# NNMF convolution block on eight cores: input laid out on the host, weights spread for four groups at once, first h a power of two, head in another order

**Profiler page.** One profiled execution on the slowest core, in us unless ns is written; L12 is line 12 of the kernel. 1 busy time (PEld: TensorE's weight loads), 2 busy tenths in 40 slices (PEclk: granted clock), 3 DMA queues, 4 the chain that ended last, 5 costly groups with the idle time before them and its releaser, 6 DMA issues.

```text
span 950.8 us, 16881 instructions; the slowest of 8 cores (943.8 to 950.8 us)
## 1 busy us (share of the span) xinstructions
PE 887.0 (93%) x6376; PEld 427.6 (45%) x6376; DVE 651.1 (68%) x1339; ACT 565.0 (59%) x1085; POOL 503.8 (53%) x526
## 2 busy tenths in 40 slices
PE   3999999999999999999999999999999999999587
PEld 1444444444544444454444445445444444544234
DVE  8668667766876766677686677768767667776621
ACT  4657557656755755675575566557557556755252
POOL 8137556555655655565565566557556555654000
PEclk9999999999999999999999999999999999999798
DMA  4022223112211311221231122123113112212242
GB/s 67 1 51 67 54 56 86 49 46 58 63 44 44 75 47 40 64 56 45 51 74 39 42 69 52 45 55 74 35 42 75 47 38 67 56 43 52 77 140 71
DMA packets 67890, 53.65 MB, mean 56 GB/s; under 512 B 26608, under 2 KB 67712, under 8 KB 67808
## 3 DMA queue, kind: packets, MB, share of 16 engines
q1 hardware_dynamic: 61920, 51.01, 21.9%
q10 hardware_dynamic: 5504, 1.20, 0.6%
q0 software_dynamic: 384, 0.35, 0.3%
HBM read 5.20 MB, written 4.42 MB: 10 GB/s over the span
## 4 chain that ended last, share of the span: by engine, by line
PE 76%; DVE 12%; ACT 5%; DMA 3%; POOL 2%; issue 1%; SPq 0%; DVEq 0%; ACTq 0%
PE ps L486 39%; PE ps L456 24%; PE ps L493 4%; PE ps L495 4%; DVE h L915 3%; PE ps L443 2%; POOL xseed L392 2%; ACT norm L612 2%; DMA r_odd<-r_even 2%; ACT norm L615 2%; DVE ps L912 1%; DVE ps L909 1%; DVE h_odd L921 1%; DMA n_scratch<-xn 1%; PE ps L597 1%
## 5 line engine op out<-in xcount | busy, mean ns | idle before, releaser
L486 PE MATMUL ps<-r_even,wt_c 128*64 128x448 f32 (+1 forms) x1200 | 405.7, 493 | 3.4 <-DMA r_odd<-r_even 1.7
L486 PE MATMUL ps<-r_odd,wt_c 128*64 128x448 f32 (+1 forms) x1200 | 405.7, 493 | 0.0
L456 PE MATMUL ps<-h_odd,wt_t 128*64 128x448 f16 (+1 forms) x1800 | 337.5, 345 | 23.7 <-DVE h_odd L925 22.8
L456 PE MATMUL ps<-h_even,wt_t 128*64 128x448 f16 (+1 forms) x1800 | 337.4, 345 | 0.0
L392 POOL TENSOR_TENSOR xseed<-xn,seed 128x448 f32<-128x448 f32 (+1 forms) x200 | 212.0, 1088 | 113.7 <-ACT seed L674 85.1
L456 PEld LDWEIGHTS ps<-h_odd,wt_t 128*64 128x64 f16 x1800 | 192.0, 109 | 167.5 <-DVE h_odd L925 33.2
L486 PEld LDWEIGHTS ps<-r_even,wt_c 128*64 128x64 f32 x1200 | 160.4, 136 | 219.4 <-issue 133.6
L408 POOL TENSOR_TENSOR h_even<-h,h_even 128x448 f16<-128x448 f32 (+1 forms) x192 | 171.2, 902 | 51.0 <-ACT h_even L694 44.3
L456 PEld LDWEIGHTS ps<-h_even,wt_t 128*64 128x64 f16 x1800 | 192.1, 109 | 0.0
L903 DVE TENSOR_TENSOR h<-h,ps 128x336 f32<-128x336 f32 (+1 forms) x200 | 109.5, 558 | 87.6 <-PE ps L486 83.8
L486 PEld LDWEIGHTS ps<-r_odd,wt_c 128*64 128x64 f32 x1200 | 160.6, 136 | 12.5 <-issue 12.5
(11 more groups left out here) (81 smaller groups left out, 624.5 us busy)
## 6 DMA issues: line engine op xcount, KB each, us to landing
r_odd<-r_even SPq DMA_DIRECT2D x100, 116.0 KB, 2.2
h_odd<-h_even SPq DMA_DIRECT2D x192, 60.0 KB, 2.0
r_odd<-r_even SPq DMA_DIRECT2D x100, 101.5 KB, 2.2
h_odd<-h_even SPq DMA_DIRECT2D x192, 45.0 KB, 2.0
x_res<-in_x_dram SPq DMA_DIRECT2D x16, 73.5 KB
y_scratch<-h SPq DMA_DIRECT2D x1, 896.0 KB, 4.2
n_scratch<-xn SPq DMA_DIRECT2D x1, 896.0 KB, 4.2
m_n<-n_scratch SPq DMA_DIRECT2D x4, 168.0 KB
```

The costliest lines, as they stand in the source:

```text
L456: last = pe.matmul(dst[tile:tile + 64], wt_t[:, w_part, g, kx, :, :] .rearrange("p a b -> p (a b)"), src[:, g, h_part, a:e, col:col + W], ...
L486: last = pe.matmul(dst[tile:tile + 64], wt_c[:, g, kx, :, :].rearrange("p a b -> p (a b)"), src[:, g, a:e, kx:kx + W], start=kx == 0, stop ...
```

**Starting point.**

| | us |
|---|---|
| time, median of two runs | 952.73 (952.69 to 952.77) |
| the profiled execution's own time | 952.64 |
| its span, first to last instruction, slowest core (core 7) | 950.8 |
| spans of the eight cores | 943.8 to 950.8 |
| PE busy | 887.0 (93%) |
| DVE busy | 651.1 (68%) |
| ACT busy | 565.0 (59%) |
| POOL busy | 503.8 (53%) |

**Reference program.**

```python
def nnmf_conv2d(x, weight):            # padding 1, 4 groups, 25 iterations
    w = abs(weight);  w = w / (w.sum(axis=(1, 2, 3)) + EPS)
    x = x / (x.sum(axis=1) + EPS)
    h = full((N, 96, 56, 56), 1 / 96)
    for i in range(25):
        recon = conv_transpose2d(h, w, padding, groups)
        ratio = x / (recon + EPS)
        h = h * conv2d(ratio, w, padding, groups)
        h = h / (h.sum(axis=1) + EPS)
    return h

x_norm = layernorm_cf(x, ln1_w, ln1_b)            # over channels
x = x + nnmf_conv2d(relu(x_norm), w_nnmf)
h = layernorm_last(transpose(x), ln2_w, ln2_b)
x = transpose(x) + gelu(h @ w1 + b1) @ w2 + b2    # 96 -> 384 -> 96
return transpose(x)
```

**Patch.**

- **Inputs.** The host lays x out twice, as `x_shifted` (128, 4, 15, 56) and `x_phases` (128, 4, 14, 56), with the unused partitions and edge rows as zeros; the weights as `w_taps` (128, 4 x 9 x 32), all four groups side by side and the same in each quadrant; the parameters of the layer normalisations as (128, 4, 4). SP loads strip A in four DMAs (one a group, 448 floats on each of 128 partitions), ACT issues `w_taps` and then strip B. The memsets of xn, w_raw, ln_par and x_res and the waits for them go. `x_mean` waits plane by plane. x_res comes in one DMA in iteration 0.
- **Weights.** Each quadrant holds all four groups, so the steps work on 1,152 elements for each partition, and the spreading is six operations of 32 x 384 each: high part on ACT, low part on DVE (`low_weights`), `wt_c` on DVE (`conv_weights`, behind a transpose). The temporaries lie in `m_hid` and `h`, which are unused then. Pool clears `wt_t` and `wt_c`.
- **First h.** h starts as 2^8 for every element, exact in float16, so the low part of h is not used in iteration 0: `transposed_first` has six steps for nine, and the first product scales the convolution by a constant. The EPS of iteration 0 is scaled to fit.
- **Order.** PE: both means, both variances, then weights and h, A0, A1, x_sum(A), the wait for x_scaled, A2, A3, B0, B1, x_sum(B), the second wait, B2, B3. DVE and ACT as in the diff. The clearing of the edges of r moves from DVE's start to behind scale B, that of the columns of h from Pool to DVE.

```diff
@@ inputs
-                    queue.dma_start(xn[Q * q:Q * q + CG, g, a:e, :], x_q[j, :, g, a - first:e - first])\
-                        .then_inc(signal, 16)
+        def load_x(queue, s):
+            for g in range(GROUPS):
+                queue.dma_start(xn[:, g, r_slots(s), :], x_shifted[:, g, r_slots(s), :]).then_inc(xn_in[s][g], 16)
@@ sync
-            load_x(sp, A, range(GROUPS), xn_in_a)
-            load_x(sp, B, SP_GROUPS, xn_in_b_sp)
+            load_x(sp, A)
+            sp.dma_start(ln_par[:, :, :], ln_params[:, :, :]).then_inc(ln_par_in, 16)
...
-                if it < 4:
-                    load_residual(it)
+                if it == 0:
+                    sp.dma_start(x_res[:, :, :, :], x_phases[:, :, :, :]).then_inc(x_res_in, 16)
@@ gpsimd
-            for part, value in enumerate(h_first_pairs):
-                pool.memset(even[:, :, part, 0:SLOTS, inner], value)
-                last = pool.memset(odd[:, :, part, 1:SLOTS, inner], value)
+            for g in range(GROUPS):
+                pool.memset(even[:, g, 0, 0:SLOTS, inner], h_fill_pair)
+                last = pool.memset(odd[:, g, 0, 1:SLOTS, inner], h_fill_pair)
             last.then_inc(h_filled, 1)
-            pool.memset(h[:, :, :, :], h_first).then_inc(h_set, 1)
-            pool.memset(x_res[:, :, :, :], 0.0).then_inc(x_res_cleared, 1)
@@ tensor
             x_mean(A)
+            x_mean(B)
             variance(LN_X, A, r_size(A))
-            x_mean(B)
-            pe.wait_ge(spread_by_act, 1)
-            pe.wait_ge(spread_by_dve, 1)
+            variance(LN_X, B, r_size(B))
+            pe.wait_ge(wt_high_set, 1)
+            pe.wait_ge(wt_low_set, 1)
+            pe.wait_ge(h_filled, 1)
             pe.wait_ge(h_edges_set, 1)
-            pe.wait_ge(h_filled, 1)
-            transposed_conv(0, A, 0)
+            transposed_first(A, 0)
+            transposed_first(A, 1)
             x_sum(A)
-            variance(LN_X, B, r_size(B))
-            transposed_conv(0, A, 1)
             pe.wait_ge(x_scaled, 1)
-            transposed_conv(0, A, 2)
-            transposed_conv(0, A, 3)
+            transposed_first(A, 2)
+            transposed_first(A, 3)
+            transposed_first(B, 0)
+            transposed_first(B, 1)
             x_sum(B)
...
+            pe.wait_ge(x_scaled, GROUPS + 1)
+            transposed_first(B, 2)
+            transposed_first(B, 3)
+            pe.wait_ge(wt_c_set, 1)
@@ scalar
+            act.dma_start(w_raw, w_taps[:, :]).then_inc(w_in, 16)
+            load_x(act, B)
...
+            for q, row in TAP_BLOCKS:          # six blocks
+                first = 3 * (row + 2 - q)
+                last = act.activation(wt_t[Q * q:Q * (q + 1), 0, :, :, row, :],
+                                      w_nrm[Q * q:Q * (q + 1)].rearrange("p (g t i) -> p g t i", g=GROUPS, i=Q)
+                                      [:, :, first:first + 3, :], ACT.Copy, scale=-W_SCALE)
+            last.then_inc(wt_high_set, 1)
             squares(LN_X, A, r_size(A), xn_plane)
             deviation_seed(LN_X, A, r_size(A), G_LN1)
...
+            squares(LN_X, B, r_size(B), xn_plane)
+            deviation_seed(LN_X, B, r_size(B), G_LN1)
             affine(LN_X, A, xn_plane, ACT.Relu, 0)
-            squares(LN_X, B, r_size(B), xn_plane)
-            x_sum_seed(A)
-            deviation_seed(LN_X, B, r_size(B), G_LN1)
@@ scalar, iteration 0
-                    for g in range(3):
-                        recon_seed(it, A, g)
+                    recon_seed(it, A, 0)
+                    recon_seed(it, A, 1)
+                    x_sum_seed(A)
                     affine(LN_X, B, xn_plane, ACT.Relu, 0)
+                    recon_seed(it, A, 2)
+                    recon_seed(it, B, 0)
                     x_sum_seed(B)
-                    recon_seed(it, B, 0)
@@ vector
+            dve.wait_ge(w_in, 16)
+            dve.scalar_tensor_tensor(w_abs, w_raw, -1.0, w_raw, ALU.mult, ALU.max).then_inc(weight_step, 1)
...
+            dve.reduce_sum(w_part[:, :], w_abs.rearrange("p (n i) -> p n i", i=Q), AX.X).then_inc(weight_step, 1)
...
+            for g in range(GROUPS):
+                taps = slice(TAPS * Q * g, TAPS * Q * (g + 1))
+                last = dve.tensor_scalar(w_nrm[:, taps], w_abs[:, taps], w_inv[:, g:g + 1], None, ALU.mult)
+            last.then_inc(w_normalised, 1)
...
+            def low_weights():
+                dve.wait_ge(wt_high_set, 1)
+                for q, row in TAP_BLOCKS:
+                    first = 3 * (row + 2 - q)
+                    last = dve.scalar_tensor_tensor(
+                        wt_t[Q * q:Q * (q + 1), 1, :, :, row, :],
...
+            def conv_weights():
+                dve.transpose(w_tr, w_nrm).then_inc(weight_step, 1)
+                dve.wait_ge(weight_step, 6)
+                for q in range(4):
+                    for row in range(2):
+                        if 0 <= q - row < 3:
+                            first = 3 * (q - row)
+                            last = dve.tensor_copy(
+                                wt_c[Q * q:Q * (q + 1), :, :, row, :],
...
             centre(LN_X, A, r_size(A), x_mean_done, xn_plane, xn_plane)
+            centre(LN_X, B, r_size(B), x_mean_done, xn_plane, xn_plane)
+            low_weights()
             scale_to_unit(0, A, r_size(A), LN1_EPS, xn_plane)
-            centre(LN_X, B, r_size(B), x_mean_done, xn_plane, xn_plane)
-            inverse(1, A, r_size(A), EPS)
+            conv_weights()
+            scale_to_unit(1, B, r_size(B), LN1_EPS, xn_plane)
+            for col in (0, W + 1):
+                dve.memset(r_even[:, :, :, col:col + 1], 0.0)
+                last = dve.memset(r_odd[:, :, :, col:col + 1], 0.0)
+            last.then_inc(r_cleared, 1)
+            dve.wait_ge(r_cleared, 1)
+            inverse(2, A, r_size(A), EPS)
             normalise_x(A)
-            scale_to_unit(2, B, r_size(B), LN1_EPS, xn_plane)
-            dve.wait_ge(r_cleared, 1)
-            dve.wait_ge(h_set, 1)
...
+                if it == 0:
+                    dve.tensor_scalar(h_plane(s, g), conv_bank(s, g), h_fill, None, ALU.mult).then_inc(u_ready[s], 1)
```

More of the change, by code:

```diff
@@ L102, in build_nnmf_block @@
         wt_c = sb("wt_c", [128, GROUPS, 3, 2, Q])
[L103 to L106, removed]
+        w_part = sb("w_part", [128, GROUPS * 9])
+        w_sum, w_inv = sb("w_sum", [128, GROUPS]), sb("w_inv", [128, GROUPS])
         negones = sb("negones", [128, 128])
@@ L257, in build_nnmf_block @@
         N_PARAM_DMA = 4
-        X_DMA = 16 * 4
+        TAP_BLOCKS = [(q, row) for q in range(4) for row in range(2) if 0 <= row + 2 - q < 3]
         LN_X, LN_Y = 0, STRIPS
@@ L309, in _ @@
             sp.dma_start(b2_sb[:, :], b2.rearrange("(c o) -> c o", o=1)).then_inc(params_in, 16)
-            def load_residual(j):
-                for g in range(GROUPS):
-                    sp.dma_start(x_res[Q * j:Q * j + CG, g, :, :], x_q[j, :, g]).then_inc(x_res_in, 16)
             def shift_ratio(it, g):
@@ L793, in _ @@
[L793 to L803 removed]
+            even, odd = (t[:, :, :, :, :].bitcast(f32) for t in (h_even, h_odd))
@@ L815, in _ @@
             dve.wait_ge(weight_step, 5)
-            dve.tensor_scalar(w_hi[:, :], w_nrm[:, :], -W_SCALE, None, ALU.mult).then_inc(weight_step, 1)
-            dve.transpose(w_tr[:, :], w_nrm[:, :]).then_inc(weight_step, 1)
-            dve.wait_ge(weight_step, 6)
-            dve.scalar_tensor_tensor(w_lo[:, :], w_nrm[:, :], -W_SCALE, w_hi[:, :], ALU.mult, ALU.subtract)\
-                .then_inc(weight_step, 1)
-            dve.wait_ge(weight_step, WEIGHT_STEPS)
-            dve.wait_ge(wt_cleared, 1)
@@ L1009, in _, with phases, quadrants @@
                                          ALU.add, ALU.add).then_inc(out_ready, 1)
-_INS = ["x", "L0_conv_ln1_w", "L0_conv_ln1_b", "L0_conv_w_nnmf", "L0_conv_ln2_w", "L0_conv_ln2_b",
-        "L0_conv_w1", "L0_conv_b1", "L0_conv_w2", "L0_conv_b2"]
+def phases(a, shift, slots):
+    rows = np.zeros((4 * slots,) + (C, W), np.float32)
+    rows[shift:shift + H] = a.transpose(1, 0, 2)
+    out = np.zeros((4, Q, GROUPS, slots, W), np.float32)
+    out[:, 0:CG] = rows.reshape(slots, 4, GROUPS, CG, W).transpose(1, 3, 2, 0, 4)
+    return out.reshape(4 * Q, GROUPS, slots, W)
+def quadrants(a):
+    out = np.zeros((4, Q) + a.shape[1:], np.float32)
+    out[:, 0:CG] = a
+    return out.reshape((4 * Q,) + a.shape[1:])
 def kernel(**inputs):
```

202 lines of the change are left out of this document (82 added, 120 removed).

**Outcome.** New time over old: 0.9972, so close to no change.

The changed kernel takes 949.88 us (median of 41 runs), the kernel before 951.8 us (median of 40). The ratio is 0.9972, 95% interval 0.9958 to 0.9985: 0.15 to 0.42% faster, about 2.7 us (1.4 to 4.0), so faster, but by far less than 2%. The profiled execution took 950.13 us with a span of 948.3, on core 4; the spans of the cores are 941.4 to 948.3.

The account below looks back on a forecast made before the run. It took PE's work in the loop as the bound, with the change acting only ahead of it: 4.1 us earlier less 1.7 for a low clock gives 2.4, so 952.73 - 2.4 = 950.3 us, range 946.0 to 954.0.

Parts of the forecast that it names:

- both low stretches: PE at 1.2 GHz after idling, once at the restart behind x_scaled (2.2 us), once at the hinge (1.7 us).
- hinge: First matmul of conv(0, B, 0), from which PE goes on into the loop; forecast at 51.4 us instead of 55.48.
- The loop is the bound and the change acts ahead of the hinge: PE's loop lines hold 63% of the span; every timing effect lies before the hinge, microsecond for microsecond.
- an iteration that costs the same: Loop iterations: unchanged from their first convolution on, so they neither gain nor lose.
- w_taps at 6.5: Input loads in the head: w_taps, issued by ACT, has landed at 6.5 us.
- Rival (d): Input loads run at the old 135 GB/s, w_taps at 11.7 us, hinge 5.2 later, 955.5 us; chance 0.12.
- x_mean(A) near 10, ahead of DVE: PE's channel mean of strip A ends near 10 us, before DVE finishes its weight steps at 11.4.
- The weight work: Head, DVE and ACT: first steps 4.9 us, high parts 3.2, low parts 3.1, conv_weights 4.4.
- The first plane of normalise_x(A) at 33.7: DVE in the head: its in-order work has this plane done at 33.7 us; before, 38.6.
- The restart: PE after 8 us idle at x_scaled: low clock adds 2.2 us to 7.3, so x_sum(B) ends at 43.4.
- The second low stretch, 1.7: Convolutions from the hinge on begin at 1.2 GHz on PE, costing 1.7 us in full.
- (a): The forecast case: low clock on the path at the restart and at the hinge, 950.3 us; chance 0.42.

Follow-up runs that it names:

- e7: The changed kernel with x_res loaded in sixteen DMAs over iterations 0 to 3, from the new layout; 952.0 us in one run.
- e6: The changed kernel with strip B's four loads issued by SP behind strip A's instead of by ACT; 948.3 us in one run.
- e3: The changed kernel with conv_weights moved on DVE from ahead of scale B to behind ratio(A, 0) of iteration 0; 948.2 us, ratio 0.9937 to the kernel before.
- e1: The changed kernel with 24 extra pairs of unused matmuls on PE ahead of the wait for x_scaled; 948.3 us, ratio 0.9939 to the kernel before.
- e2: The changed kernel with 14 and 12 extra pairs of matmuls in PE's two holes between x_sum(B) and the first forward convolution; 948.3 us, ratio 0.9937.
- e4: The changed kernel with B0, B1, x_sum(B) ahead of PE's x_scaled wait, and ACT's seed of B's sum ahead of seeds B0 and A2; 941.5 us, ratio 0.9863.

**Why the prediction was right, and where it missed.**

The forecast was 2.4 us faster, and 2.7 (1.4 to 4.0 by the interval) were measured. The mechanism holds: both low stretches lie on the path and take back a part of an earlier hinge. That the number fits so well is in part luck. The head and iteration 1 account for only 1.4 us in the two profiles, terms were off in both directions, and the rest of the 2.7 has no row behind it.

**The loop is the bound and the change acts ahead of the hinge.** Right for the bound. Not quite for the loop: "an iteration that costs the same" hid 0.1 to 0.7 us in iteration 1 of the kernel before, 0.4 on the mean, which are gone. I had booked x_res at nothing; e7 says that it is not the number of loads.

**w_taps at 6.5.** Right: w_abs starts at 5.55 to 7.28, mean 6.44. The 5.5 by the fit of the Trainium skill ("DMA: Bandwidth & Descriptors", "Anatomy of one DMA"), which was measured on DMAs issued by GpSimd where ACT issues this one, is met by the fastest cores only. Rival (d) was dead with it; core 4's windows from 6 to 12 us show 272 to 292 GB/s.

**x_mean(A) near 10, ahead of DVE.** This step failed. The first plane came at 5.5 to 7.2 instead of before 5. PE sums a plane in 1.5 us at the start (5.99 for four; the granted clock reads 1.00 in these windows, but the pace is that of the low level), so four planes take 6 us and can't be through near 10. Centre A started at 13.24 on the mean, not 11.4, and DVE stood for it on all cores, 1.45 to 3.3 us (2.06 in the rows above), and another 0.3 to 0.5 for x_mean(B). I had worked out the landing of a queue's last byte and not that of each plane. e6 shows the part of it that sharing with strip B cost, 1.0 us at centre A; why the first plane is late in both, it does not show.

**The weight work.** w_abs to the last scaling 4.6 (forecast 4.9), high parts 2.94 (3.2), low parts 3.17 (3.1). conv_weights was mis-sized: 1.37 + 1.99 = 3.4 against 4.4, as the six copies take 0.33 each and not 0.45. This gave back one of the two microseconds just lost.

**The first plane of normalise_x(A) at 33.7.** At 35.4 on core 4 and 34.7 on the mean. DVE has no wait worth naming from centre B to there, and ACT's seed is 2.0 us ahead of its use (forecast 2.7), as e3 shows.

**The restart.** Right in its cost: clock at 0.50, 9.95 us on core 4 to the end of x_sum(B) (forecast 9.5), of which the low clock is 2.2 to 2.6 (forecast 2.2; e1). Wrong in the idle time ahead of it, 5.56 us for 8, since A0 started at 24.14, behind the variance of B; nothing on the path hung on that.

**The hinge at 51.4, 4.1 us earlier.** It is at 52.58 on the mean, 2.4 earlier. Of the missing 1.7, 0.8 is A2's late start (34.7 against 33.9: what x_mean(A) lost, less what conv_weights gave back), and 0.4 the two stretches behind it (9.8 against 9.5 to the end of x_sum(B), 8.07 against 8.0 from there). The other half microsecond is the reference: I took core 7, at 55.48, where the mean was 54.98, because three cores (0, 1 and 5) had not dropped their clock in the old head: their variance matmuls of A took 3.27 us where core 7's took 4.97.

**The second low stretch, 1.7.** Right, 1.5 on the mean (e2), from nothing on cores 0 and 7 to 2.2 on cores 1 and 4. The hinge minus this leaves 0.9 us; iterations 1 and 2 gave about 0.45. That is 1.4, and by 1.4 the mean span of the eight cores fell between the two profiles (946.4 to 945.1). The time, by the slowest core of all runs, says 2.7. The remaining 1.3 us are open: the spans of the cores in one profile differ by more than that.

**The chances.** (a) came about in kind, both low stretches on the path. The case that I did not have among the rivals is the one that e4 shows: the changed order itself parks x_sum(B) behind a wait that it does not need. I had written the sentence ("though the input of x_sum(B) is ready near 32") and did not price it; with the seeds' places on ACT it was worth 7.4 us.

**What to carry to other kernels.**

Where a head is a chain over several engines, list for every wait what stands behind it on its engine and strike out what does not need it: the places of three calls on PE and two on ACT were worth three times the whole change. Less work on an engine ahead of a point where it becomes the bound can make that point start at the low clock; here 1.5 of 1.83 us were given back, and filling the hole with real work (e4) was better than filling it with dummies (e1). A load is due when its first consumer needs its first plane, so order and share of the queues count for each plane, not for the sum of bytes.

**What the runs showed of the hardware.**

- PE's clock falls on each core at a moment of its own. Behind x_sum(B) of the changed kernel the granted clock reaches 0.50 near 46 us on cores 5 and 6 and only at 52 to 53 on cores 2 and 3, with the same program. At the hinge the first matmul took 0.47 us on cores 0 and 7, where the clock was back at 1.00, and 0.79 on cores 1, 4, 5 and 6.
- The longer gap is not always the one that costs. In the head of the kernel before, the eight variance matmuls of A took 3.27 us behind 3.61 us of idleness on core 0, and 4.97 behind 2.25 on core 7. One core's trace is a sample of this, not the kernel.
- In iteration 1 of the kernel before, the second half of a ratio copy took 3.95 us to land on core 0, against a median of 2.2 for these copies, and PE stood 0.50 us for it. The x_res loads of iteration 0 had been issued by 62.7 us and this core's DMA engines were empty from 66 to 70; those of iteration 1 were issued at 92.24, two microseconds behind the copy. What delays the copy was not tried.
